# Keys' and queries' projections by column halves, alternating, for three attentions

## The edit

Three pairs of projections (L0 of both batches, L2 of batch 0) are cut in two halves of columns and interleaved: keys' first half, queries' first half, keys' second half, queries' second half. For batch 0 the loads of the attention's first groups are issued ahead of the last of these. L0's queries get two slots of their own for the parts, in room that is loaded later. All five lists in `ORDER` are new, over the whole kernel (the strings are left out here).

```diff
         part_slots = slots([sb(f"parts{i}", [P, PARTS, BLK], BF16)[:, :, :] for i in range(2)] + [
-            wC[:, at:at + 768].bitcast(BF16).rearrange("p (r s) -> p r s", r=PARTS) for at in (6144, 6912)])
+            wC[:, at:at + 768].bitcast(BF16).rearrange("p (r s) -> p r s", r=PARTS) for at in (6144, 6912, 0, 768)])
...
-            def tensor(self, pe):
+            def tensor(self, pe, cs=range(CC)):
                 w = wt[self.wname]
-                for n, (c, bl) in enumerate(self.items):
+                for n, c, bl in self.turns(cs):
...
+        class PartsOf(Stage):
+            def __init__(self, parts, c):
+                self.parts, self.cs, self.beats = parts, (c,), parts.beats
+
+            def tensor(self, pe):
+                return self.parts.tensor(pe, self.cs)
...
-            st["q"] = Parts(lane_d, b, "L0", "q", st["n1"], "L0qkv", 0, 0.25, quarter(0), ("bq", 0), (), pace=b + 1)
+            st["q"] = Parts(lane_d, b, "L0", "q", st["n1"], "L0qkv", 0, 0.25, quarter(0), ("bq", 0), (), pace=b + 1, slots_at=(4, 5))
...
+        def halves(b, keys, queries, *begin):
+            k, q = S_[b][keys], S_[b][queries]
+            return [PartsOf(k, 0), PartsOf(q, 0), PartsOf(k, 1), *begin, PartsOf(q, 1)]
...
-            ([mods["L0"]], [StackRows(), early(0, "v")] + of(0, "n1") + [ValueOnes()] + of(0, "k", "q") + [begin_win] + of(0, "v"), [Rest(3), LoadTokens(1), Rest(1)]),
-            (of(0, "win"), [early(0, "so"), early(1, "v")] + of(1, "n1", "k") + [context0] + of(1, "q", "v") + [begin_win1],
+            ([mods["L0"]], [StackRows(), early(0, "v")] + of(0, "n1") + [ValueOnes()] + halves(0, "k", "q", begin_win) + of(0, "v"), [Rest(3), LoadTokens(1), Rest(1)]),
+            (of(0, "win"), [early(0, "so"), early(1, "v")] + of(1, "n1") + halves(1, "k", "q")[:2] + [context0] + halves(1, "k", "q")[2:] + of(1, "v") + [begin_win1],
...
-            ([mask, load_l2co] + of(0, "n4", "k2", "q2") + [begin_self] + of(0, "v2") + [context2], of(1, ("e", 0, "n"), ("e", 0))),
+            ([mask, load_l2co] + of(0, "n4") + halves(0, "k2", "q2", begin_self) + of(0, "v2") + [context2], of(1, ("e", 0, "n"), ("e", 0))),
```

More of the change, by code:

```diff
@@ L193 @@
     "tensor": (
[L194 to L205, removed]
@@ L206 @@
-        "2324233323332244114353222113433445422473234cda1e82423344426144524164425132624312724432Zr4"),
-    "vector": (
[L208 to L218, removed]
@@ L219 @@
-    "scalar": (
[L220 to L226, removed]
+        "19211123112rma414141411251242242d224a371j1j1j2l2885o914221734241V9218121f2426132246222b4a23253e35e536564ec6223436121"
@@ new lines @@
+        "6264628651d4226152314626ca22aa2a6a6a2533354562254223223318896163274221a4612327ag6e6424264123656744245111224228462245"
+        "2224a22248a132334d8264264a286a6c685514216758oda1o311f1c32552i4424678213b1i7b112721ae24d72213413271i131g24nd224215l23"
+        "2a284r2325eb2c616111216141424243e62121216163214163213581Ze4612112h45884443137s1117232n3914232226915122246222272Y2u13"
+        "142375521G161s2v15224d1Zxb5321ZK15822ZA2a254a222429292929291937342239242412522424123a921212141212121612141223281Za61"
@@ new lines @@
+        "2528263a7312624f3634313933433634313325133113363434221126411636348342123j363136231346373133221433413524242626343d65a9"
+        "23351Z59323142326121253d312423a2i2d2d112224241z475352282j3H234d1691437a12217322221c43462Z1d72423151411152a1412191514"
+        "14111222191919153224123b44345224224a94221412142614123813121r642122263b5631353344313636313545392116263634421634353433"
+        "21451632353433211233163235335213311637353437344d5621262736374226612228541k4d1423132X972726261615441c2628221a212c2615"
@@ new lines @@
+        "22235643352a347474631a6518463426933624421a64112726422Z0d62726242525121712151215172912172919291724122b342424142412222"
+        "42412241k9412111414121h1d1d1d1d1d131b2U662a27263942162419241a344d3a23192417363c4534363d3a344d3d3d36273a13321c3736363"
+        "3354d3d3d3621163933153435211a231a344d3c2e2d29263c3d4a242Q1c2a19452519291ra912152426316e82234k63222322354432313214413"
+        "73222133232433631323431445422473234cda1e8242776241423222416232125142623312724432Zr4"),
+    "vector": (
+        "0M5Q1815271455776441153163a52263425128514411b31153g4a2p89dai15m6bh31682162d4439271h212hdg218722591c513Z31c6hb12141b2"
+        "1i862411162G32231a25231725231c2423112c3k234212181K11172s2432152va288525z334r4248434j434743464b4p4a4r48468J551lhh333w"
+        "524v8g6Ec1a9185A6v6c622813121k5f6i6c723y553n56825E423221213421932A39418i8o8c4345424m434Bgbdi3353111d24341k544k8c68c6"
+        "ge6261b7hc743k543g58m7a8323o9ee9c261213153666591116k646c8112135q3e544242e632121232121a323a623Z88e636d6k625k5c62g2175"
+        "Z068697B122e8u5159363218144428586824444222242Zh5k12141828121614141414221ad3l2kH3g423cs66yb2246j443a3i9622245636bg521"
+        "2222674521444641252122422225654122243563924342462165432247832141aa2189c5832241242187656423212121446c6349c3i3c343m6a9"
+        "m2g142a3634f662386c68426652142222345832561222122ew31171cG315i7652n66we222392121125i722222225832222274521444255431251"
+        "226246415521222222244125212222226525212222323553222122226255k54b66436567312121224144942c4124216565842123724242e37383"
+        "83a343635336964646257623a643696323432383336a4245754145842123424242clb92pz1a4g483856c2b842121Z2b62415222412441824251k"
+        "742424225c39262425441434241a222822421354142c22255a42161622262e555414222429585418242824411452162824255o322tbT64ubfG43"
+        "d35359635c932376352343533313364356532343564dad6832kbcd353336393338353735647a1Zp4"),
@@ new lines @@
+    "scalar": (
+        "0Z6md968e518653S66wZjr9646453166y764Kk3146949321e48311Zf5uf8cj848c7115898q711bjc3f26a2b74626172728757479717e7b621i75"
+        "7d631e717nc977334m49fh4foh8c8a858Bor6g18273957117f72Gqlgc13o48uq6bl5l8e57dedc9BV1q5o76ed7y7c76lx681w621pcc3i4o3f4ScZ"
+        "216645D565s5l825e5i5mVW441Oi447485622224654242444322622224832644f342222224a52222244342224224c748Tg41252527232b47f3k4"
+        "43g381432a41h3o4838i6347244793Oj4764d4a443216544844341mYZdi42222443424424e322423224632222224463222222446322244483226"
+        "2322483222262248768o83146Ic67843344g323614384232344442347641a6443432123444a232143476443Lj61264444a444b42144834144yFY"
+        "3i4g4846361Pga2425284e3822262446342825284g362624244c342421244k3622242646342c21244k342c444l7Y8Xg414aof4731zm747342344"
+        "4a33212324439bbjf4pi343449443544743ZC8"),
@@ L227 @@
     "pool": (
-        "0ZUr5Qb8381ARc6ZfZz8341wRc6ZWZBJZZZZZZZZf54Za73DN3"),
+        "0ZZ7r5Qb8381ARc6ZfZz8341wRc6ZWZBRZZZZZZZZf54Za73DN3"),
     "sync": (
-        "011060281050510c110908408408608108108128r0r02801801o80880871g0bz51gd1017g01062M06M01010M20Z410a10Zv10ZZC02E01Ec0Ej10"
-        "a0Zmk0E610q0EB0Zh03ZZ0j0I80Dt0wg16e0q220l0601010W20611080Ztk0Zm40w606b0we1020q80680q80680q80wc0wT0Zn10c"),
+        "0222e0h110508908b08408208108128110u0r01w01gc28b0g06j05030g80g73g67016w01g02M10M20Z410110ZK10ZZZh03Ec0Et1Zm710d0Ew0EB"
@@ L232 @@
+        "0Zh03ZZ0j0I60Dv1Cg10e1020ql0601010Z351040w20Wl0Zm30w210206d0wg0we0q806a0q806c0WH0Z5c0i10c"),
 }
@@ L360, in build_program @@
         ld_tm = [count(f"ld_tm{b}", 16) for b in range(B)]
-        st_parts = [count(f"st_parts{i}", 16) for i in range(4)]
+        st_parts = [count(f"st_parts{i}", 16) for i in range(6)]
         ld_kx = [count(f"ld_kx{b}", 16) for b in range(B)]
@@ L829, in __init__, with turns @@
                 self.beats = 2 * pace * (len(self.items) + 1)
+            def turns(self, cs):
+                return [(n, c, bl) for n, (c, bl) in enumerate(self.items) if c in cs]
             def stored(self, c):
                 return [st_parts[self.slots_at[n % 2]][self.key, c, bl] for n, (ci, bl) in enumerate(self.items) if ci == c]
-            def tensor(self, pe):
+            def tensor(self, pe, cs=range(CC)):
                 w = wt[self.wname]
-                for n, (c, bl) in enumerate(self.items):
+                for n, c, bl in self.turns(cs):
                     k = (self.key, c, bl)
@@ L854, in tensor, with scalar @@
                     yield from rest(self.pace)
-            def scalar(self, ac):
+            def scalar(self, ac, cs=range(CC)):
                 if self.bias_ready is not None:
@@ L875, in scalar, with pool @@
                     yield from rest(2 * self.pace)
-            def pool(self, po):
+            def pool(self, po, cs=range(CC)):
                 yield from rest(2 * self.pace)
-                for c, bl in self.items:
+                for _, c, bl in self.turns(cs):
                     if self.rope:
@@ L887, in pool, with vector @@
                     yield from rest(2 * self.pace)
-            def vector(self, ve):
+            def vector(self, ve, cs=range(CC)):
                 yield from rest(2 * self.pace)
-                for c, bl in self.items:
+                for _, c, bl in self.turns(cs):
                     yield from self.split(ve, c, bl)
@@ L930, in split, with sync @@
                 yield from rest(1 if self.rope else 2)
```

(20 more changed lines are left out.)

## The program it belongs to

```python
def qkv(h):
    t = (h @ qkv_W).reshape(b, n, 3, H, HD)
    q, k, v = (t[:, :, 0], t[:, :, 1], t[:, :, 2])
    return (_apply_rope(q, cos, sin), _apply_rope(k, cos, sin), v)

def _attn(q, k, v, mask):
    scale = 1.0 / np.sqrt(HD)
    s = jnp.einsum('bqhd,bkhd->bhqk', q, k) * scale
    s = jnp.where(mask, s, jnp.finfo(s.dtype).min)
    a = jax.nn.softmax(s, axis=-1)
    return jnp.einsum('bhqk,bkhd->bqhd', a, v)
```

## Baseline

| | before |
|---|---|
| time, median of 3 runs | 2468.3 us (2467.3 to 2474.87) |
| the profiled execution | 2470.3 us, span 2468.8 us |
| TensorE matmul busy | 2295.3 us (93%) |
| TensorE weight load busy | 1203.3 us (49%) |
| VectorE busy | 1673.9 us (68%) |
| ScalarE busy | 1265.5 us (51%) |
| GpSimd busy | 372.2 us (15%) |
| mean granted TensorE clock | 0.962 |
| chain that ended last, by engine | TensorE 75%, VectorE 14% |

### One profiled run, no edit

One profiled execution on the slowest core, in us unless ns is written; L12 is line 12 of the kernel. 1 busy time (PEld: TensorE's weight loads), 2 busy tenths in 40 slices (PEclk: granted clock), 3 DMA queues, 4 the chain that ended last, 5 costly groups with the idle time before them and its releaser, 6 DMA issues.

```text
span 2468.8 us, 37030 instructions
## 1 busy us (share of the span) xinstructions
PE 2295.3 (93%) x13127; PEld 1203.3 (49%) x13127; DVE 1673.9 (68%) x5149; ACT 1265.5 (51%) x2434; POOL 372.2 (15%) x409
## 2 busy tenths in 40 slices
PE   6888799989997989999989999998999999999987
PEld 2675355655664645554445555543444343334554
DVE  5677977864335765567877676758786778884563
ACT  2444545542322225555636665645766747776653
POOL 3013533342201100000200010000001010002021
PEclk9999999998997979999989999999999989999998
DMA  6566520000001320101222100042230133110120
GB/s 225 150 188 200 174 70 30 24 12 5 14 2 46 103 33 14 27 31 36 99 67 86 47 29 14 20 139 78 88 57 14 39 109 96 49 36 12 52 73 17
DMA packets 150940, 160.63 MB, mean 65 GB/s; under 512 B 33407, under 2 KB 120274, under 8 KB 150492
## 3 DMA queue, kind: packets, MB, share of 16 engines
q1 hardware_dynamic: 150756, 158.28, 22.1%
HBM read 97.39 MB, written 60.19 MB: 64 GB/s over the span
## 4 chain that ended last, share of the span: by engine, by line
PE 75%; DVE 14%; ACT 3%; DMA 3%; POOL 2%; issue 2%; SPq 1%; DVEq 0%; POOLq 0%; ACTq 0%
PE bank L1251 10%; PE bank L1223 9%; PE bank L1198 9%; PE bank L1785 9%; PE bank L1808 7%; PE bank L1227 4%; PE bank L2291 4%; PE bank L849 3%; PE bank L2471 3%; PE bank L1705 2%; DVE max L1330 2%; PE bank L765 2%; PE bank L2293 2%; PE bank L1061 2%; DVE stats L717 1%
## 5 line engine op out<-in xcount | busy, mean ns | idle before, releaser
L1265 ACT ACTIVATE work<-bank 128x512 f32<-128x512 f32 (+1 forms) x1216 | 687.7, 595 | 381.4 <-PE bank L1227 178.7
L1327 DVE CUSTOM_DVE_ANT_0 bank<-bank,weights 128x512 f32<-128x512 f32 x512 | 348.0, 700 | 122.2 <-PE bank L1198 120.5
L1198 PE MATMUL bank<-k_stack,q_stack 97*128 97x512 bf16 x896 | 354.8, 401 | 34.5 <-DVE max L1330 16.5
L1330 DVE TENSOR_REDUCE max<-bank 128x1 f32<-128x512 f32 x512 | 335.1, 684 | 62.4 <-PE bank L1198 58.9
L1223 PE MATMUL bank<-q_stack,k_stack 99*128 99x512 bf16 x896 | 339.2, 383 | 2.5 <-ACT work L1265 2.0
L1785 PE MATMUL bank<-hT,weights 128*128 128x512 f32 x512 | 255.7, 613 | 5.5 <-ACT work L1835 2.9
L1198 PEld LDWEIGHTS bank<-k_stack,q_stack 97*128 97x128 bf16 x896 | 88.1, 98 | 246.3 <-DVE max L1330 109.1
L1227 PEld LDWEIGHTS bank<-ident_b,weights 128*128 128x128 bf16 x2048 | 157.8, 97 | 102.5 <-issue 8.8
L1808 PE MATMUL bank<-weights,work 128*128 128x256 f32 x768 | 195.3, 384 | 3.8 <-DVE work L1875 3.5
L1227 PE MATMUL bank<-ident_b,weights 128*128 128x128 bf16 x2048 | 198.0, 218 | 0.0
L1808 PEld LDWEIGHTS bank<-weights,work 128*128 128x128 f32 x768 | 140.9, 190 | 68.1 <-issue 29.8
(11 more groups left out here) (232 smaller groups left out, 3617.8 us busy)
## 6 DMA issues: line engine op xcount, KB each, us to landing
q_stack<-parts_q SPq DMA_DIRECT2D x60, 384.0 KB, 4.0
parts_q<-parts SPq DMA_DIRECT2D x46, 384.0 KB, 2.5
k_stack<-parts_k SPq DMA_DIRECT2D x40, 384.0 KB, 4.8
weights<-parts_q SPq DMA_DIRECT2D x36, 384.0 KB, 3.5
parts_q<-parts SPq DMA_DIRECT2D x46, 256.0 KB, 2.9
parts_k<-parts SPq DMA_DIRECT2D x24, 384.0 KB, 2.6
parts_k<-parts SPq DMA_DIRECT2D x24, 256.0 KB, 2.9
weights<-in_L_e_w SPq DMA_DIRECT2D x12, 512.0 KB, 5.8
```

Source lines behind the costliest of these rows:

```text
L1198: m = pe.e.matmul(bank.ap[:, :], self.q(g)[0:MAX_ROW, h, qt * P:(qt + 1) * P], k_stacks[self.key, g].ap[0:MAX_ROW, h, half * BLK:(half + 1 ...
L1265: ac.e.activation(p.ap[0:self.nk, :], banks[self.key, "exp", g, i].ap[0:self.nk, :], ACT.Exp).then_inc(*probs.tick((self.key, g, i)))
L1327: ve.e.tensor_tensor_reduce(bank[:, :], bank[:, :], mask_bias[:, qt, half * BLK:(half + 1) * BLK], 1.0, -3.4e38, ALU.add, ALU.max, to).the ...
L1330: ve.e.tensor_reduce(to, bank[:, :], AX_X, ALU.max).then_inc(*maxima.tick((self.key, g, i)))
```

## A guess before measuring

TensorE was taken to bound the kernel, so only its idle time and slow clock could be regained: 8 + 1 + 2 - 1, about 10 us, giving 2458 us, with a range of 2446 to 2472 us.

## Measured

About level: a run takes 0.35% less time than it did.

The changed kernel takes 2466.6 us (median of 19 runs, 2456.64 to 2472.34) against 2474.8 us for the kernel before (19 runs, 2467.3 to 2482.54). The ratio is 0.9965, with a 95% interval of 0.9954 to 0.9975: faster by 0.35%, some 8.7 us (the medians lie 8.2 us apart). The two profiled executions are less far apart, 2468.8 and 2465.0 us of span, because the profiled one of before is a fast one of its kernel (2470.3 us, 4.5 us under its median), and that of the changed kernel lies at its median.

A forecast was written before the change was run, and what follows sets the result against it.

The forecast's parts named there:

- The kernel gets about 10 us faster, to 2458 us.: Whole kernel: gains at three stretches, less reordering, sum to about 10 us; faster by over 0.3% had chance 0.62.
- The wait of 5.10 us for a slot of the parts disappears.: After the keys' first turns in L0: queries' own slots remove TensorE's wait for stores, counted as 4 us.
- Loads of the first groups go out 7 to 10 us sooner, so that the attention's matmuls fill the wait of 7.04 us.: Ahead of the first attention: the queries' early first half lets loads go sooner and fills the second gap, counted as 5 us.
- The front is worth 8 us.: First attention's stretch: 4 us and 5 us for two waits, less 2 for crowding, plus 1 for clock: about 8 us.
- Ahead of batch 1's attention 0 to 2 us, around L2's 1 to 3 us.: Idle time of 6.4 us before batch 1's window attention and 8.7 us around L2's: gains of 0 to 2 and 1 to 3 us.
- What is gained early should stay; the reordering of the rest may take some 3 us in gaps.: Behind the stretches TensorE is nearly always busy, so early gains stay; reordering may give or take some 3 us.
- The prediction's own strongest case against itself: Later stages: new lists add ten waits of 2 us, costing 20, about 2478 us; slower by over 0.3% had chance 0.14.

The follow-up runs named there:

- the front of the change alone: New lists and L0 changes up to the last window attention, then the order and L2 projections of the kernel before: 2457.7 us, 0.9930 of the kernel before.
- everything but the front: Kernel before up to the last step of the window attentions (about 200 us), then the new lists with L2's halves: 2477.1 us, 1.0006 of the kernel before.

## Afterwards

### Why the prediction was right in its size, and which step failed

The main cause of the measured outcome is the start of layer L0's first window attention, 14.5 us earlier in the trace (47.9 instead of 62.4 us; the queries' own slots, the loads issued ahead of the last stores and a modulation step that VectorE does sooner all have a part in it), of which the new order of the later stages gives about half back. With the front of the change alone the kernel took 2457.7 us, a ratio of 0.9930 (0.9913 to 0.9946) or 17 us less; with everything but the front its ratio to the kernel before was 1.0006 (0.9992 to 1.0019); the whole change measures 0.9965 (0.9954 to 0.9975), or 8.7 us less.

- *The kernel gets about 10 us faster, to 2458 us.* The difference was met (8.7 us). The absolute time was 2466.6 us, because the kernel before, timed beside it, took 2474.8 us and not the 2468.3 us of its first three runs.
- *The wait of 5.10 us for a slot of the parts disappears.* It did: all matmuls of the two projections run in one piece of 14.08 us. The queries' own slots are a condition of the rest and no mere 4 us. With the queries back in the keys' slots and all else changed, the kernel took 2478.6 us, 12 us more than the changed one; the first attention then started at 56.3 us, and batch 1's projections waited too.
- *Loads of the first groups go out 7 to 10 us sooner, so that the attention's matmuls fill the wait of 7.04 us.* They went out 12.2 us sooner (42.6 instead of 54.8 us), and they are needed: with the queries' second half stored ahead of them, the first scores waited 4.62 us for the keys and began at 53.1 us, and the kernel took 2470.5 us, 4 us more. But the gap was not filled by the attention. TensorE waited there for a modulation step of VectorE, and the attention still stands behind it; the wait fell to 0.78 us because VectorE does that step at 47.1 instead of 61.5 us: its work on the parts ahead of it ends at 41.5 instead of 52.3 us, and the step stands no longer behind most of the statistics and a step that waited 2.12 us for GpSimd. This is read off the two traces; no run takes the new place of that step back. The wait stayed at 0.78 us with the loads put back.
- *The front is worth 8 us.* This term was too small: 14.5 us at the first scores, and 17 us at the end for the front alone.
- *Ahead of batch 1's attention 0 to 2 us, around L2's 1 to 3 us.* Batch 1 has a part in the front that was not told apart. For L2's halves no gain shows: from the last weighted sum of the top-16 attention to the first scores of L2 it took 300.5 us before and 300.4 after. They were never run alone.
- *What is gained early should stay; the reordering of the rest may take some 3 us in gaps.* This is the step that failed. Behind the early front, the rest of the change costs 8.6 us (0.9965 instead of 0.9930). The changed kernel with the top-16 stage alone in the old order took 2463.4 us (0.9946, 0.9933 to 0.9960), 4.7 us less, so about half of the loss points to that stage, at the edge of what the runs can tell. The loss is not in more idle time either. With the same number of matmuls in the stage, TensorE idled for 38.1 us in the old order (the kernel with the early front alone) and 38.4 in the new one (the kernel with all but the front), but was busy for 310.2 and 317.6 us at mean clocks of 0.95 and 0.93. The most visible gap, 3.78 us ahead of the first top-16 scores, was shortened to 1.30 us by one moved step, and the kernel took the same time within the uncertainty (0.9955 against 0.9965).

The prediction's own strongest case against itself, new lists with waits in later stages and a clock that falls after them, came true in part: the later lists do cost 8.6 us, and the clock in the stage is a little lower. Whether new waits cause it is not shown: in the stage the new order has two waits of 2.8 to 4.8 us that the old one hasn't, and the old one has another of 3.9 to 4.8. The outcome was still a gain because the front gave twice what was counted.

The two errors, a front taken too small and a loss taken too small, cancelled. That the difference came out right is luck to that extent.

What stays open: why the new order spends more time at the lower clock with the same idle time. Which waits are long differs between the orders. The one that a run shortened, at the stage's entry, changed nothing; the others were not touched alone. It is also open whether the remaining difference between the kernel with the stage's old order (0.9946) and the one with the early front alone (0.9930) is real, and what in it belongs to L2's halves. Last, the loss did not show behind the old front: there the same later lists cost 0.06% with an uncertainty of 0.13%, though that trace has the longer stage as well.

### What to carry to other kernels

An early stage that starts sooner is worth its whole shift only if every list behind it stays as good; when a change brings a local restructuring and a new global order, time the two separately by joining the old and the new order at a stage's border. Here that doubled the gain, from 0.9965 to 0.9930 of the kernel before. Here, alternating two producers paid only with buffers for both: with shared slots the kernel lost everything it had won (2478.6 against 2474.8 us before). Put the loads that a waiting stage needs ahead of stores that nobody needs yet: six stores ahead of them on the issuing queue cost 4 us here. The Trainium skill, "DMA: Bandwidth & Descriptors", section "Anatomy of one DMA — SWDGE (gpsimd) path", says that a DMA's wait on a semaphore happens on the issuing sequencer before dispatch; the trace agrees: in the changed kernel SyncE's queue issued nothing for 6.4 us ahead of 53.7 us, waiting for VectorE. What stands ahead in that queue counts too: with the six stores put ahead, the first loads of the keys moved from 42.6 to 47.6 us.

### What the runs showed of the hardware

Equal idle time does not mean equal clock. In the top-16 stage the kernel with the early front alone and the one with all but the front leave TensorE idle for 38.1 and 38.4 us, but it is busy for 310.2 and 317.6 us for the same number of matmuls, at clocks of 0.95 and 0.93. In the changed kernel with one wait shortened by 2.5 us the lower clock did not go away: the stage's clock was 0.93, against 0.94.

The clock also varies where neither the lists nor the waits differ. From 62 to 216 us the kernel before ran at 0.97, and the kernel with all but the front, with the same lists up to there, at 0.94 for 6 us more. Around 1250 us the changed kernel and the one whose queries use the keys' slots run the same lists, and both wait 4.9 and 4.7 us for the keys of L2's second attention; the granted clocks of the two windows are 0.78 and 0.88:

```profile
1235.00:1290.00 55.00, 43.76 (x182) 23.22 (x181) 40.70 (x118) 18.23 (x32) 3.17 (x3) 0.78 0.26 70
```

```profile
1247.00:1302.00 55.00, 42.97 (x207) 23.11 (x205) 42.88 (x126) 20.75 (x36) 3.17 (x3) 0.88 0.26 72
```

The second got 25 records of matmuls further in the same 55 us. The Trainium skill, "TensorE: Matmul & The Clock Gate", section "What's actually happening", says that the number of slow matmuls at a kernel's start varies from run to run with the phase of the clock gate. The windows here lie in the middle of a kernel; they show that the clock varies there too, and not what makes it vary. So a single trace can't weigh a change of 3 us, nor safely one of 6, and the 19 runs of one kernel here spread over 15 us.
